# The second feed-forward layer's accumulators begin as copies, and x and b2 are added in the recurrence

### What does this kernel compute?

```python
xn = layernorm(x)
q, k, v, g = xn @ Wq * 256**-0.5, xn @ Wk, xn @ Wv, xn @ Wg    # 4 heads
gk = log_sigmoid(xn @ Wgk1 @ Wgk2 + bgk2) / 16
# per head, token by token:
S = S * exp(g_t)[:, None] + k_t[:, None] * v_t[None, :];  o_t = q_t @ S
o = o * rsqrt(mean(o * o) + 1e-5) * g_norm_weight * silu(g)
out = x + o @ Wo + relu(xn @ w1 + b1) @ w2 + b2
```

### Which lines change?

The accumulators are no longer loaded from x. In units 0 to 7 the first product that reaches each half row is copied from its bank (`tensor_copy`), the others are added as before. x and b2 come in the recurrence: SyncE loads one row block of x at a time into one of two buffers `xr`, GpSimd adds b2 to it and then adds it to the accumulator `ac[j % 4]` (in two instructions of 128x1024, in its loop over the 64 chunks, at head 1 of row block j), and `wo_add` waits for that. b2 is loaded after stage B's last weights are split, and lies elsewhere.

```diff
@@ -170,7 +170,8 @@
     acc_kb = {0: 0, 1: 4, 2: 56, 3: 60, 4: 140, 5: 76, 6: 80, 7: 84, 8: 88, 12: 92, 9: 96, 13: 100,
               10: 104, 14: 64, 11: 68, 15: 72}
     acc = [put(acc_kb[j], f"f_acc{j}", [128, D]) for j in range(NJ)]
-    b2bc = put(144, "b_b2bc", [128, D])
+    b2bc = put(202.5, "k_b2bc", [128, D])
+    xr = [put(160 + 4 * i, f"k_xr{i}", [128, D]) for i in range(2)]
     triu = put(144, "c_triu", [128, 128])
     w2f = [put(kb, f"b_w2f{i}", [128, 2, 2, 512]) for i, kb in enumerate((148.5, 198.5, 43))]
     vT2 = put(51, "b_T2", [128, 512])
@@ -256,8 +257,6 @@
     b_order = sorted(((n, i) for n in range(NB) for i in B_POS), key=lambda z: 7 * z[0] + B_POS[z[1]])
     pb_no = {z: n + 1 for n, z in enumerate(b_order)}
     rows_of = lambda n: (8 * bunits[n][1] + bunits[n][2], 8 * bunits[n][1] + JC + bunits[n][2])
-    row_order = [r for n in range(8) for r in rows_of(n)]
-    row_no = {r: n + 1 for n, r in enumerate(row_order)}
 
 
     NP = 16
@@ -904,14 +903,15 @@
 
             j1, j2 = rows_of(n)
             j, d = {1: (j1, 0), 2: (j1, 0), 6: (j1, 1), 3: (j1, 1), 7: (j2, 1), 5: (j2, 1), 4: (j2, 0)}[i]
-            if n < 8:
-                v.wait_ge(s_b2, row_no[j])
             v.wait_ge(s_pb, pb_no[n, i])
             if i in (2, 7, 3):
                 v.wait_ge(s_add, add_no[n, {2: 1, 7: 5, 3: 6}[i]])
             dsl = slice(d * 512, d * 512 + 512)
-            v.tensor_tensor(out=acc[j][:, dsl], in0=b_bank(n, i)[:], in1=acc[j][:, dsl],
-                            op=ALU.add).then_inc(s_add, 1)
+            if n < 8 and i in (1, 6, 5, 4):
+                v.tensor_copy(acc[j][:, dsl], b_bank(n, i)[:]).then_inc(s_add, 1)
+            else:
+                v.tensor_tensor(out=acc[j][:, dsl], in0=b_bank(n, i)[:], in1=acc[j][:, dsl],
+                                op=ALU.add).then_inc(s_add, 1)
 
         for n in range(NB + 2):
             for i, back in ADD_ORDER:
@@ -977,6 +977,7 @@
             dsl = slice(dp * 512, dp * 512 + 512)
             if j >= JC:
                 v.wait_ge(s_out[j % JC], 32 * (j // JC))
+            v.wait_ge(s_b2, 2 * j + 2)
             v.wait_ge(s_w, 2 * (NH * j + NH - 1) + dp + 1)
             v.scalar_tensor_tensor(out=ac[j % JC][:, dsl], in0=wo_bank(dp)[:], scalar=1.0,
                                    in1=ac[j % JC][:, dsl], op0=ALU.mult, op1=ALU.add).then_inc(s_wacc, 1)
@@ -1468,12 +1469,17 @@
             gp.wait_ge(s_vs, 4 * w + 3)
             gp.tensor_tensor(out=src[4], in0=B21, in1=src[6], op=ALU.add).then_inc(s_vs, 1)
 
-        def add_b2(rows):
-            for j in rows:
-                gp.wait_ge(s_x[j], 32)
-                gp.wait_ge(s_b2in, 16)
-                gp.tensor_tensor(out=acc[j][:], in0=acc[j][:], in1=b2bc[:],
-                                 op=ALU.add).then_inc(s_b2, 1)
+        def add_x(j):
+            gp.wait_ge(s_x[j], 32)
+            gp.wait_ge(s_b2in, 16)
+            gp.tensor_tensor(out=xr[j % 2][:], in0=xr[j % 2][:], in1=b2bc[:], op=ALU.add).then_inc(s_b2, 1)
+            gp.wait_ge(s_b2, 2 * j + 1)
+            if j < JC:
+                gp.wait_ge(s_add, 7 * NB)
+            else:
+                gp.wait_ge(s_out[j % JC], 32 * (j // JC))
+            gp.tensor_tensor(out=ac[j % JC][:], in0=ac[j % JC][:], in1=xr[j % 2][:],
+                             op=ALU.add).then_inc(s_b2, 1)
 
         def prep_load(k):
             b = k % 2
@@ -1534,12 +1540,8 @@
             if kind(q) != "F":
                 continue
             f = q - Q0F
-            if q == NQ - 2:
-                gp.dma_start(out=b2bc[:], in_=b2_l.broadcast_to([128, D])).then_inc(s_b2in, 16)
             if q >= NQ - 2:
                 w2_sums(q - NQ + 2)
-            if q == NQ - 1:
-                add_b2((0, 4, 1))
             gp.wait_ge(s_r21, q + 1)
             if f > 1:
                 gp.wait_ge(s_hst2[q % 2], 16 * (f // 2))
@@ -1553,22 +1555,18 @@
             gp.wait_ge(s_S2, f + 1)
             gp.tensor_tensor(out=b21[:], in0=b21[:], in1=S2b[:], op=ALU.add).then_inc(s_S4, 1)
 
-        add_b2((5,))
         for p in range(2):
             gp.wait_ge(s_hst1[p], 16 * NW)
             gp.wait_ge(s_hst2[p], 16 * NW)
         gp.wait_ge(s_hlo, 5 * NF)
         for n in range(NB + 3):
             g = bunits[min(n, NB - 1)][0]
-            if 0 < n < 7:
-                add_b2(rows_of(n + 1))
             if n < NB and n % 8 in W2_SUM and g + 1 < NG2:
                 w2_sums(2 * (g + 1) + W2_SUM[n % 8])
             if n == 6:
                 prep_load(0)
                 prep_load(1)
             if n == 8:
-                gp.wait_ge(s_b2, NJ)
                 gp.memset(triu[:], 1.0).then_inc(s_triu, 1)
                 gp.wait_ge(s_triu, 1)
                 gp.affine_select(out=triu[:], in_=triu[:], compare_op=ALU.is_ge, fill=0.0, base=0,
@@ -1586,8 +1584,14 @@
                         gp.dma_start(out=y_d[j * C:(j + 1) * C, :],
                                      in_=acc[j][:]).then_inc(s_ys[Y_PAIR[j]], 16)
 
-        for i in range(NI - NH):
+        gp.wait_ge(s_vl, 7 * NW)
+        gp.dma_start(out=b2bc[:], in_=b2_l.broadcast_to([128, D])).then_inc(s_b2in, 16)
+        for i in range(NI):
             h = i % NH
+            if h == 1:
+                add_x(i // NH)
+            if i >= NI - NH:
+                continue
             for c2 in range(2):
                 gp.wait_ge(s_Sh, 2 * i + c2 + 1)
                 gp.tensor_tensor(out=Slo[h][c2][:], in0=Sst[h][c2][:], in1=Shi[h][c2][:],
@@ -1645,9 +1649,6 @@
                 sy.wait_ge(s_hst2[1], 16 * NW)
             sy.dma_start(out=w2f[2 if w == 1 else w % 2][:].rearrange("p a b c -> p (a b c)"),
                          in_=w2_l[w]).then_inc(s_w2in[w % 2], 16)
-
-        def load_acc(j):
-            sy.dma_start(out=acc[j][:], in_=x_hbm[j * C:(j + 1) * C, :]).then_inc(s_x[j], 16)
 
         def store_h(q, part):
             w, p = quads[q][1]
@@ -1705,10 +1706,7 @@
                 load_w2(0)
             if q == NQ - 2:
                 load_w2(1)
-                load_acc(0)
-                load_acc(4)
                 load_h(0)
-                load_acc(1)
             if q == NQ - 1:
                 sy.wait_ge(s_vl, 14)
                 load_h(1)
@@ -1718,13 +1716,8 @@
             store_h(q, 0)
             store_h(q, 1)
         sy.wait_ge(s_pa, 7 * NQ)
-        for j in (5, 2, 6, 3, 7):
-            load_acc(j)
         load_w2(2)
         load_w2(3)
-        for j in row_order:
-            if j not in (0, 1, 4, 5, 2, 6, 3, 7):
-                load_acc(j)
 
         def load_r(i):
             j, h = i // NH, i % NH
@@ -1765,6 +1758,13 @@
             sy.wait_ge(s_ys[y], 32)
         load_wo(3)
 
+        def load_xr(j):
+            if j > 1:
+                sy.wait_ge(s_b2, 2 * j - 2)
+            sy.dma_start(out=xr[j % 2][:], in_=x_hbm[j * C:(j + 1) * C, :]).then_inc(s_x[j], 16)
+
+        load_xr(0)
+
         def out_row(j):
             sy.wait_ge(s_wacc, 2 * j + 2)
             sy.dma_start(out=out_hbm[j * C:(j + 1) * C, :], in_=ac[j % JC][:]).then_inc(s_out[j % JC], 16)
@@ -1780,6 +1780,8 @@
                 out_row(j - 1)
             if i % NH == 2 and 0 < j <= NJ - JC:
                 row_back(j - 1 + JC)
+            if i % NH == 0 and j + 1 < NJ:
+                load_xr(j + 1)
             if i + NR < NI:
                 load_r(i + NR)
         out_row(NJ - 1)
```

### Where does the old version spend its time?

One profiled execution on the slowest core, in us unless ns is written; L12 is line 12 of the kernel. 1 busy time (PEld: TensorE's weight loads), 2 busy tenths in 40 slices (PEclk: granted clock), 3 DMA queues, 4 the chain that ended last, 5 costly groups with the idle time before them and its releaser, 6 DMA issues.

```text
span 2837.5 us, 49268 instructions; the slowest of 8 cores (2823.3 to 2837.5 us)
## 1 busy us (share of the span) xinstructions
PE 2703.4 (95%) x15589; PEld 1525.3 (54%) x15720; DVE 1559.7 (55%) x2302; ACT 1193.6 (42%) x2256; POOL 795.9 (28%) x646
## 2 busy tenths in 40 slices
PE   3889999999999999999999879999999999999999
PEld 2678888887444444444444324444444455555554
DVE  5764444443466657777777766566666533333333
ACT  4655555554555554444444412321010144444443
POOL 3441111110244433333333454431110122222221
PEclk7999999999999999999999989999999999999999
DMA  4122222221233333333333577963333853333331
GB/s 149 46 89 78 89 89 85 90 98 57 69 110 91 118 112 128 133 134 134 134 130 120 169 230 223 208 188 128 134 134 106 299 183 134 122 126 134 127 115 47
DMA packets 171479, 361.04 MB, mean 127 GB/s; under 512 B 10080, under 2 KB 108400, under 8 KB 163040
## 3 DMA queue, kind: packets, MB, share of 16 engines
q1 hardware_dynamic: 164032, 333.48, 35.5%
q0 software_dynamic: 7200, 24.41, 3.5%
HBM read 217.14 MB, written 140.51 MB: 126 GB/s over the span
## 4 chain that ended last, share of the span: by engine, by line
PE 87%; DMA 4%; DVE 3%; issue 2%; ACT 2%; POOL 1%; SPq 0%; ACTq 0%; DVEq 0%; POOLq 0%
PE pb L438 9%; PE pb L442 9%; PE pb L440 9%; PE pb L426 6%; PE pb L429 6%; PE pb L428 6%; PE pb L520 6%; PE pb L522 6%; PE pb L523 6%; PE pb L606 4%; PE pb L605 4%; PE pb L604 4%; DMA b_h<-h_d 3%; PE pb L592 1%; PE pb L583 1%
## 5 line engine op out<-in xcount | busy, mean ns | idle before, releaser
L438 PE MATMUL pb<-a_xc,a_w1c 128*128 128x512 bf16 x1344 | 510.6, 380 | 9.9 <-ACT a_b L1003 6.4
L440 PE MATMUL pb<-a_xc,a_w1c 128*128 128x512 bf16 x1344 | 510.6, 380 | 0.0
L442 PE MATMUL pb<-a_xc,a_w1c 128*128 128x512 bf16 x1344 | 510.6, 380 | 0.0
L913 DVE TENSOR_TENSOR f_acc<-pb,f_acc 128x512 f32<-128x512 f32 x448 | 305.2, 690 | 238.6 <-PE pb L523 227.2
L520 PE MATMUL pb<-b_w2c,b_h 128*128 128x512 bf16 x878 | 336.3, 383 | 36.1 <-DMA b_h<-h_d 20.4
L522 PE MATMUL pb<-b_w2c,b_h 128*128 128x512 bf16 x878 | 336.3, 383 | 1.1 <-issue 0.2
L523 PE MATMUL pb<-b_w2c,b_h 128*128 128x512 bf16 x878 | 335.9, 383 | 0.9
L426 PE MATMUL pb<-a_w1c,a_xc 128*128 128x256 bf16 x896 | 248.1, 277 | 30.7 <-ACT v_b L1003 28.3
L426 PE MATMUL pb<-a_wvg,a_xc 128*128 128x256 bf16 x896 | 245.4, 274 | 8.8 <-ACT v_b L1003 5.9
L1593 POOL TENSOR_TENSOR st_l<-st_S,st_h 128x512 bf16<-128x512 f32 x120 | 136.3, 1157 | 405.7 <-ACT st_h L1003 405.7
L428 PE MATMUL pb<-a_w1c,a_xc 128*128 128x256 bf16 x896 | 248.1, 277 | 0.0
(11 more groups left out here) (197 smaller groups left out, 4712.5 us busy)
## 6 DMA issues: line engine op xcount, KB each, us to landing
b_h<-h_d SPq DMA_DIRECT2D x64, 896.0 KB, 5.0
h_d<-a_h SPq DMA_DIRECT2D x32, 1280.0 KB, 4.8
k_rb<-rb_d SPq DMA_DIRECT2D x64, 640.0 KB, 3.9
rg_d<-v_gs SPq DMA_DIRECT2D x64, 256.0 KB, 2.2
rb_d<-v_st SPq DMA_DIRECT2D x64, 256.0 KB, 2.3
a_w1f<-w_l SPq DMA_DIRECT2D x16, 1024.0 KB, 7.3
h_d<-a_h SPq DMA_DIRECT2D x32, 512.0 KB, 6.5
b_w2f<-w_l SPq DMA_DIRECT2D x16, 1024.0 KB, 9.3
```

Of the source, the lines that this page charges most:

```text
L438: te.matmul(out, W[:, i - 1, 0, ks], X[:, i - 1, 0, :, k, :], start=(fresh and k == 0), stop=False, skip_group_check=True)
L440: te.matmul(out, W[:, i - 1, 0, ks], X[:, i - 1, 1, :, k, :], start=False, stop=False, skip_group_check=True)
L442: last = te.matmul(out, W[:, i - 1, 1, ks], X[:, i - 1, 0, :, k, :], start=False, stop=(k == 3), skip_group_check=True)
L913: v.tensor_tensor(out=acc[j][:, dsl], in0=b_bank(n, i)[:], in1=acc[j][:, dsl], op=ALU.add).then_inc(s_add, 1)
```

### What were the times without the change?

| what | value |
|---|---|
| time, median of 3 (lowest to highest) | 2845.01 us (2841.97 to 2845.71) |
| profiled execution: its own time, and span of the slowest core | 2839.08 us, 2837.5 us |
| spans of the eight cores | 2823.3 to 2837.5 us |
| busy over the span: TensorE, VectorE, ScalarE, GpSimd | 95%, 55%, 42%, 28% |
| TensorE's share of the chain that ended last | 87% |
| stage B: matmuls recorded in 1600 to 1650, 1650 to 1700, 1700 to 1750, 1900 to 1950 us | 149, 138, 223, 228 |
| granted clock in the same four stretches | 0.86, 0.83, 1.00, 1.00 |
| share of DMA time in the same four stretches | 0.68, 0.75, 0.72, 0.33 |
| loads of accumulators from x: number, first and last issue | 16, 1604.0 and 1658.4 us |
| adds of b2 by GpSimd: number, median, first and last start | 16, 2366 ns, 1623.4 and 1706.3 us |
| load of an h tile: median and longest time to landing | 5.0 and 22.4 us |

### What did the forecast say?

At the start of stage B, TensorE was taken to be bounded by three stalls, not its rate or clock. Gains of 5.7 + 9.1 + 5 + 5 = 25 us, less 1 us for transfers, gave 2821 us, range 2810 to 2834.

### Did it help?

Faster: a run takes 0.81% less time than it did.

The changed kernel took 2824.77 us (median of 4 runs, 2822.94 to 2828.21) beside 2845.36 us for the kernel before; the ratio is 0.9919, with a 95% interval of 0.9894 to 0.9943. In some executions, one of 3177.14 us of the kernel before among them, the cores of one die or of both ran at a lower granted clock and took longer; every ratio leaves these out, and so do all medians and means from here on (2845.01 us for the kernel before, 20.2 us above the changed one). The profiled execution took 2828.21 us, and its slowest core is core 3 (2826.6 us); the eight cores now lie between 2804.8 and 2826.6 us, 21.8 us apart, where they were 14.2 us apart.

What follows compares the result with a forecast made beforehand.

Steps and rivals of the forecast that it cites:

- The wait of 5.7 us for the sum of x and b2: Start of stage B: TensorE's second stall, while VectorE idles for GpSimd's sum behind a load of x; predicted to go whole.
- The wait of 9.1 us for a tile of h: Start of stage B: TensorE's third stall, its load queued behind eight loads of x; predicted to go, 9.1 us.
- The first wait of 8.8 us: Start of stage B: TensorE's stall until VectorE's first adds; predicted to lose 5 us as weight splits ahead get faster.
- The clock gives back 5 us: Start of stage B: two half-clock stretches after the second and third stalls return to full clock, some 2.5 us each.
- the slow clock after the first wait stays: Start of stage B: the slow clock behind the 8.8 us stall was left unchanged, with no gain counted.
- the sum had 19.8: Start of stage B: predicted cuts of the three stalls, 5.7, 9.1 and 5 us, without the clock's 5 us.
- took off 1 us for transfers: Busy start of the recurrence: transfers of x and b2 now falling there were predicted to cost 1 us.
- GpSimd's two instructions for each row fit into the recurrence: Recurrence: two more GpSimd instructions for each of 16 rows, some 2.4 us each, fit in, GpSimd being busy 48 of 200 us.
- The fear that TensorE would wait for the state's low parts (32 us): Recurrence: GpSimd's adds or wait for x delay TensorE 2 us in each of 16 rows, ending at 2853 us; slower had 0.03.
- the 25 of the sum: Start of stage B: total predicted gain, 5.7 + 9.1 + 5 + 5 = 25 us, from stalls and clock.

### Why was the prediction right, and which of its terms were off?

**The main cause.** The kernel is 0.8% faster, 2824.77 beside 2845.36 us, because three waits of TensorE where the second feed-forward layer begins, two for VectorE and one for a tile of h, shrink from 22.3 to 4.1 us in sum on the mean core, and the slow clock behind them goes. In its first 120 us each core gets 516 matmuls done instead of 386, which at 0.2155 us each is 28 us. The larger part belongs to the sixteen loads of x, not to the instructions of GpSimd, though each alone does much of the harm: with the loads put back alone the same stretch had 427 matmuls and the kernel took 2842.39 us, not to be told from the kernel before (ratio 0.9996, 0.9971 to 1.0021); with GpSimd's instructions put back alone it had 451, and the kernel took 2835.15 us (0.9965, 0.9939 to 0.9992).

**The wait of 5.7 us for the sum of x and b2 goes whole.** Right. On the core that ended last it is 0.2 us after. VectorE copied the first product from its bank in 0.67 us and waited for nobody; the copies brought nothing by themselves, since an add takes 0.69.

**The wait of 9.1 us for a tile of h goes, because eight loads of x stood before it.** Right, nearly whole: 0 to 3.4 us of waits for tiles are left on a core, 1.5 on average. With the loads put back alone a wait of 11 to 16 us returned on every core; on one of them the tile was then issued at 1647.60 us, behind eight loads of x whose issuing began at 1640.23. With GpSimd's instructions put back alone the wait was at most 1.2 us.

**The first wait of 8.8 us loses 5 us, because VectorE's weight splits run beside GpSimd.** Right, and a little small: it fell from 7.8 to 8.8 us over the cores to 2.5. With GpSimd's instructions back, each of 2.3 us, the splits took 2.38 us instead of 0.68, and the wait was 6.4 to 7.8 us. VectorE's adds from a bank take 0.69 us in either case. The Trainium skill, "SBUF — State Buffer", section "Who interferes with whom", says that a VectorE instruction with two inputs in SBUF contends with a GpSimd instruction that reads SBUF, and one with at most one such input, outside the modes that use both of VectorE's ports, does not. The trace agrees in both: the splits have both inputs in SBUF, the adds have one in PSUM.

**The clock gives back 5 us, and the slow clock after the first wait stays.** The first half was right in kind: two stretches at a granted clock of 0.50 and 0.53 are at 1.00. Its size was generous for these two: 10 and 14 matmuls took 3.94 and 5.54 us of busy time and would take 2.2 and 3.0 us at 0.2155 us each, 4.3 us less in sum. The second half was wrong: after the remaining wait of 2.5 us the granted clock was 1.00 from 1624 to 1640 us, where it had been 0.69 from 1637 to 1645 us after a wait of 8.8.

**The start gave 28 us and not 25.** On the mean core the waits in question fell by 18.2 us, where the sum had 19.8. A fourth wait, for ScalarE just ahead of them, was not in the sum: it fell from 4.1 to 2.3 us on every core. It belongs to GpSimd's instructions, since it was 4.1 us with these put back alone and 2.3 with the loads put back alone. What is left of the 28 us, some 8 us, is put down to the clock as an estimate. It would cover the two stretches above, the one after the first wait, and the one after the wait for ScalarE, where core 3 did 15 matmuls in 5 us at 0.58 before and 20 at 0.80 after.

**The sum missed a term: the gain runs into other traffic.** The prediction took off 1 us for transfers and looked for them at the start of the recurrence only. But from 1720 to 1900 us the tiles of h share the DMA engines with the preparation of the output weights, which takes 40.0% of their time on the slowest core (1700 to 1880 us), and there a tile lands in 11.7 us at the median. The kernel before lost time there too (38.1% and 8.9 us on the same core); with the preparation moved to later units it took 2832.49 instead of 2839.84 us (ratio 0.9959, 0.9943 to 0.9976). The changed kernel loses more: 784 matmuls on average instead of 810, and on core 3, which ended last with the change, 714 instead of 801, 87 times 0.2155 or 18.7 us. With the preparation moved, both run this stretch at full rate, and the change is worth 28.1 us (2832.49 against 2804.39) instead of 20.2, or 25.3 instead of 18.4 by the mean span of all cores. So the collision takes back some 6 to 8 us. Why the changed kernel suffers more from the same preparation was not isolated. On core 3 GpSimd's first subtraction of the preparation starts at 1679.01 us instead of 1716.28, 37 us earlier, while TensorE is some 28 us ahead; that the two meet at other points is argued, not shown. The Trainium skill, "DMA: Bandwidth & Descriptors", section "Issuing engines are not separate DMA queues", says that transfers started by different engines end up on the same 16 DMA engines and interleave there. The trace agrees: SyncE's tiles of h landed in 11.7 us at the median beside the transfers that GpSimd issued, and in 4.5 us with most of these moved away.

**GpSimd's two instructions for each row fit into the recurrence.** Nearly right: from the last matmul of the feed-forward layer to the end it is 588.6 to 588.9 us over the cores, against 586.9 to 587.0 before, 1.7 us more. The fear that TensorE would wait for the state's low parts (32 us) did not come true. GpSimd waited 21.4 us for the first row of x, and nothing waited for it. What grew beside it is VectorE's split of the scores, 128x128 with both inputs in SBUF: from 292 to 715 ns on average, and to 2393 ns at worst, beside instructions of GpSimd of 2350 ns. That this is the path of the 1.7 us is likely but not shown, since the profile names no wait of TensorE over 0.2 us there and no run took it away.

The forecast was 2821 us with a range of 2810 to 2834; the time came out 3.8 us above it. On the mean core the start gave 3 us more than the 25 of the sum, the middle took 5.6 us back, and the recurrence cost 0.7 us more than the 1 us allowed. That the number came so near is partly luck: two misses of the sum, the slow clock that did not stay and the collision that was not seen, pull in opposite directions.

### What carries over to other kernels?

Where a load that gates the matrix engine stands in a queue behind loads that could come later, move those first; taking away compute beside it gave back 41 matmuls of 130 here, and the matrix engine waited longer for the same load (15.9 us instead of 9.0 on one core). When a stage is made to start earlier, look at what background traffic it now meets: here moving that traffic took the changed kernel from 2824.77 to 2804.39 us (timed on two occasions). And initialise an accumulator by copying its first product where the other terms can be added in a stage that has engines to spare.

### What did the runs show of the hardware?

- Beside a long GpSimd instruction that reads SBUF, a short VectorE instruction with two SBUF inputs took about as long as GpSimd's, at either of two sizes: splits of 128x512 went from 0.68 to 2.38 us beside instructions of 2.3 us, and the longest split of 128x128 from 0.29 to 2.39 us beside instructions of 2.35 us.
- Waits of TensorE of 5.7, 8.8 and 9.1 us were followed by a granted clock of 0.50 to 0.69. The length of the wait alone does not settle what follows a short one: on core 3 of the changed kernel the granted clock was 1.00 after a wait of 2.5 us, but 0.50 (1614 to 1616 us) after one of 2.3 us that ended 12 us earlier.
- Loads of 896 KB took 4.5 us to land at the median with GpSimd's queue at 7.1% of the DMA engines' time, and 11.7 us with it at 40.0% (8.9 us at 38.1% in the kernel before); which core suffered most changed from run to run: core 3 ended last in the profiled execution (2826.6 us), core 5 in the next (2821.5 us).
